# Rows of h1 from a DMA crossbar transpose of 16-bit halves in a fused state-space and feed-forward layer

## The diff under test

The eight TensorE transposes of h1_t are left out. After h1_hi, ScalarE copies h1_t as 16-bit words into h1_halves, first all low halves, then all high halves. SyncE waits for it and issues one DMA transpose of the 128 x 2048 halves into h1_turned. At the place of the copy out of PSUM, ScalarE weaves the halves back into the 32-bit words of h1. TensorE no longer waits for that copy before it turns h2, and the scratch size given to the DMA is set to 1024.

```diff
+        h1_halves, h1_turned = sb("h1_halves", [P, 2, L], U16), sb("h1_turned", [P, 2 * NB, P], U16)
...
+        def halves_of(words):
+            return words.bitcast(U16).rearrange("p (l r) -> p r l", r=2)
...
+            def turn_h1(t):
+
+                sp.wait_ge(S["h1cut"], t + 1)
+                sp.sem_inc(S["h1go"], 1)
+                sp.dma_start_transpose(h1_turned[:, :, :], h1_halves[:, :, :].rearrange("p r l -> p (r l)"))\
+                    .then_inc(S["h1turn"], 16)
+
+            turn_h1(0)
             sp.wait_ge(S["x_t"], 1)
             load_x(3, 1)
+            turn_h1(1)
+            turn_h1(2)
...
                 if more:
                     sp.wait_ge(S["x_t"], t + 1)
                     load_x(t + 3, 1 - par)
+                if not (isinstance(t, int) and t + 2 > TILES):
+                    turn_h1(t + 2)
                 sp.wait_ge(S["fin"], NC * t + NC)
                 store(t, par)
...
-                    for k in range(NB):
-                        last = pe.transpose(p_b[:, k * P:(k + 1) * P], h1_t[:, k, :], ident)
-                    last.then_inc(S["h1row"], 1)
                 if nxt:
+                    pe.sem_inc(S["x_go"], 1)
...
-                    pe.wait_ge(S["h1_sb"], t + 1)
...
                 act.activation(h1_hi[:, :, :], h1_t[:, :, :], ACT.Copy).then_inc(S["h1hi"], 1)
+                act.activation(h1_halves[:, :, :], halves_of(h1_t[:, :, :].rearrange("p k c -> p (k c)")), ACT.Copy)\
+                    .then_inc(S["h1cut"], 1)
...
-                    act.wait_ge(S["h1row"], t + 1)
+                    act.wait_ge(S["h1turn"], 16 * (t + 1))
                     if feed:
                         act.wait_ge(S["h2_s"], 2 * t)
-                    act.activation(h1[:, :], p_b[:, :], ACT.Copy).then_inc(S["h1_sb"], 1)
+                    act.activation(halves_of(h1[:, :]), h1_turned[:, :, :].rearrange("p (r k) c -> p r (k c)", r=2), ACT.Copy)\
+                        .then_inc(S["h1_sb"], 1)
...
-    nc = _bacc.Bacc("TRN2", target_bir_lowering=False, num_devices=1)
+    nc = _bacc.Bacc("TRN2", target_bir_lowering=False, num_devices=1, dynamic_dma_scratch_size=1024)
```

More of the change, by code:

```diff
@@ L10 @@
 I32 = mybir.dt.int32
+U16 = mybir.dt.uint16
 ALU = mybir.AluOpType
@@ L153, in build @@
                  "angles waves turn_low power_done x_sw x_t g_prod g_done g_hi_s g_split q_done q_hi_s q_split "
-                 "h1T h1_t h1hi h1lo h1row h1_sb mvar1 rs1 y_mm h2_s h2T h2hi h2lo mvar2 rs2 h2b "
+                 "h1T h1_t h1hi h1lo x_go h1cut h1go h1turn h1_sb mvar1 rs1 y_mm h2_s h2T h2hi h2lo mvar2 rs2 h2b "
                  "ar_mm base0 gated hwT hw_split u_done u_hi_s u_split t_sum_s0 t_sum_s t_sum_hi_s t_sum_done ld_bias o_mm fin").split()
```

## The computation

```python
h = s4d_kernel(log_dt, x, B, inv_A_real, A_imag, 1024)       # [64, 128, 1024]
h = concatenate([broadcast(cls_tok), h], axis=1)             # [64, 129, 1024]
h = h + s4_convolution(layernorm(h), ...)                    # "h1" -> "h2", causal, along the 1024
h = h + ffn(layernorm(h), W_base, b_base, W_router, b_router, lora_A, lora_B)
# ffn: x @ W_base.T + b_base, plus LoRA experts weighted by sparsemax(x @ W_router.T + b_router)
```

## Baseline

| | before |
|---|---|
| median of 3 runs | 1645.74 us |
| span of the profiled execution | 1642.7 us |
| PE (TensorE) busy | 1581.3 us, 96% |
| DVE (VectorE) busy | 1204.6 us, 73% |
| POOL (GpSimd) busy | 958.3 us, 58% |
| ACT (ScalarE) busy | 481.2 us, 29% |
| PE in the chain that ended last | 94% |
| DMA queue of the loads and stores | 45.53 MB, 10.9% of 16 engines |
| mean granted TensorE clock | 0.992 |

### Its profile

One profiled execution on the slowest core, in us unless ns is written; L12 is line 12 of the kernel. 1 busy time (PEld: TensorE's weight loads), 2 busy tenths in 40 slices (PEclk: granted clock), 3 DMA queues, 4 the chain that ended last, 5 costly groups with the idle time before them and its releaser, 6 DMA issues.

```text
span 1642.7 us, 28002 instructions
## 1 busy us (share of the span) xinstructions
PE 1581.3 (96%) x9834; PEld 1518.7 (92%) x9834; DVE 1204.6 (73%) x2514; ACT 481.2 (29%) x760; POOL 958.3 (58%) x1209
## 2 busy tenths in 40 slices
PE   2589999999999999999999999999999999999998
PEld 1579999999999999999999999999999999999998
DVE  5777777777777777777777778777777777787774
ACT  2632323232232323232322323232323222222220
POOL 1376566655656565666556565656665665656550
PEclk9889999999999999999999999999999999999999
DMA  4200101100110111011001101110111011011101
GB/s 94 93 2 23 30 14 29 29 19 24 29 29 14 29 29 29 14 29 29 21 22 29 29 14 29 29 29 14 29 29 25 19 29 29 14 29 29 29 13 39
DMA packets 28181, 45.75 MB, mean 28 GB/s; under 512 B 13618, under 2 KB 18107, under 8 KB 28164
## 3 DMA queue, kind: packets, MB, share of 16 engines
q1 hardware_dynamic: 28164, 45.53, 10.9%
HBM read 11.69 MB, written 33.82 MB: 28 GB/s over the span
## 4 chain that ended last, share of the span: by engine, by line
PE 94%; DVE 2%; DMA 1%; ACT 1%; issue 0%; SPq 0%; DVEq 0%
PE p_f L371 19%; PE p_f L373 19%; PE p_f L372 19%; PE p_a L371 9%; PE p_a L372 8%; PE p_a L373 8%; PE p_b L486 4%; PE p_b L517 4%; PE p_a L392 2%; PE p_x L490 1%; PE p_x L372 1%; PE p_x L371 1%; PE p_x L373 1%; DMA g_b<-in_k_half 1%; PE p_x L491 0%
## 5 line engine op out<-in xcount | busy, mean ns | idle before, releaser
L371 PE MATMUL p_f<-wa_hi,h_hi 128*128 128x386 f32 (+1 forms) x1560 | 536.7, 344 | 0.0
L373 PE MATMUL p_f<-wa_hi,h_lo 128*128 128x386 f32 (+1 forms) x1560 | 530.5, 340 | 0.0
L372 PE MATMUL p_f<-wa_lo,h_hi 128*128 128x386 f32 (+1 forms) x1560 | 530.0, 340 | 0.0
L371 PEld LDWEIGHTS p_f<-wa_hi,h_hi 128*128 128x128 f32 x1560 | 294.2, 189 | 5.0
L372 PEld LDWEIGHTS p_f<-wa_lo,h_hi 128*128 128x128 f32 x1560 | 295.6, 189 | 2.6
L373 PEld LDWEIGHTS p_f<-wa_hi,h_lo 128*128 128x128 f32 x1560 | 294.8, 189 | 0.0
L765 POOL TENSOR_TENSOR power<-wave,size 128x128 f32<-128x128 f32 x64 | 60.4, 944 | 292.4 <-ACT wave L577 292.4
L810 POOL TENSOR_TENSOR g_a<-g_a,g_b 128x1024 f32<-128x1024 f32 x64 | 153.4, 2397 | 112.0 <-DVE g_b L1046 112.0
L825 POOL TENSOR_TENSOR h_bias<-h,biases 128x1024 f32<-128x1024 f32 x65 | 154.9, 2383 | 93.0 <-DVE h L1112 93.0
L1068 DVE SCALAR_TENSOR_TENSOR res<-p_f,rstd,res 128x250 f32<-128x250 f32 x65 | 31.1, 478 | 201.6 <-PE p_f L373 201.6
L1033 DVE BATCH_NORM_STATS2 st<-h 128x6 f32<-128x512 f32 x260 | 166.6, 683 | 4.0 <-ACT h L665 1.8
(11 more groups left out here) (177 smaller groups left out, 3265.8 us busy)
## 6 DMA issues: line engine op xcount, KB each, us to landing
out<-res SPq DMA_DIRECT2D x129, 256.0 KB, 3.1
res<-in_L_ffn_W_base SPq DMA_DIRECT2D x8, 512.0 KB, 3.5
x_in<-in_x SPq DMA_DIRECT2D x64, 64.0 KB, 2.7
biases<-in_L_ffn_lora_A SPq DMA_DIRECT2D x8, 64.0 KB, 3.1
h<-in_L_ffn_lora_B SPq DMA_DIRECT2D x1, 512.0 KB
h_t<-kpad SPq DMA_DIRECT2D x1, 512.0 KB, 5.2
biases<-in_L_ffn_b_base SPq DMA_DIRECT2D x1, 512.0 KB, 3.0
g_a<-in_k_half SPq DMA_DIRECT2D x1, 256.0 KB
```

The source lines that it names most:

```text
L371: pe.matmul(o, x_hi, y_hi, start=start, stop=False)
L372: pe.matmul(o, x_hi, y_lo, start=False, stop=False)
L373: return pe.matmul(o, x_lo, y_hi, start=False, stop=stop)
```

## Forecast, written ahead of the run

The prediction took TensorE to bound the loop: 0.87 us saved a step over 65 steps is 57 us, the replacement hidden in idle time, so 1645.7 - 57 = 1589 us, with a range of 1583 to 1720 us.

## On the chip

Run time went down by 2.8%.

| | before | after |
|---|---|---|
| median of 4 runs | 1645.78 us | 1598.47 us |
| range of the runs | 1644.43 to 1647.01 | 1597.78 to 1599.93 |
| span of the profiled execution | 1642.7 us | 1595.8 us |
| PE busy | 1581.3 us | 1530.8 us |
| ACT busy | 481.2 us | 694.2 us |

The ratio is 0.9716, 95% interval 0.9702 to 0.973: 47.3 us less, where the forecast had 57 us.

What follows compares the result with a forecast made beforehand.

Steps and rivals of the forecast that it cites:

- 57 us: Whole loop: gain forecast from dropping the eight h1 transposes on TensorE, 0.87 us a step over 65 steps.
- the replacement would run in idle time: Loop, ScalarE: the extra work of the new path, 65 x 2.8 us, was claimed to fall in idle time.
- an allowance of 6.8 us: Between the cut's end near 812.1 and the second copy's latest start at 818.9: 6.8 us left for the DMA transpose.
- some 8 us could pass after the cut before TensorE waited: Slack behind the cut: about 8 us before TensorE waits, 9 us before the gain is gone.
- each of the two copies of 2048 halves takes 1.9 us: ScalarE's two new copies: 1.9 us each, estimated at 0.83 ns an element from copies of 1024 and 256 elements.
- a step without the eight should be 0.87 us shorter if nothing else turns late: TensorE in each step: leaving out the eight h1 transposes saves their 0.87 us, since everything behind them follows in order.
- The sum: Forecast total for the kernel: 65 steps' gain of 57 us taken from 1645.7 us, giving 1589 us.

## Review

### Why the prediction was right, and 10 us too hopeful

The kernel went from 1645.78 to 1598.47 us, a ratio of 0.9716 (0.9702 to 0.973), where 1589 us were forecast. The main cause of the gain is that TensorE, which bounds each of the 65 steps, is rid of its eight transposes of h1: with these left out and only a plain copy of h1_t to h1 in their place (so that the rows of h1 are not tokens), the kernel took 1595.75 us and had the same step of 22.965 us as with the whole change (23.747 before).

- That the replacement would run in idle time was right. The cut, the DMA transpose and the weaving, added to the kernel before beside its TensorE transposes, left the step at 23.747 us and moved the time by 1.7 us (ratio 1.001, 1.0001 to 1.002). The transpose landed 4.3 us after its issue, against a plain 512 KB transfer's 3.4 us and an allowance of 6.8 us.
- That some 8 us could pass after the cut before TensorE waited holds as far as it was tried: with two transposes in a row ScalarE could start weaving only 7 us after the end of the cut, at 804.60 where the cut had ended at 797.64, and a step rose by 0.015 us. Where the loss begins was not tried.
- That each of the two copies of 2048 halves takes 1.9 us was right for the cut (1.894 us) and wrong for the weaving (2.553 us). It cost nothing in the loop, since VectorE was busy with the products of g until then.
- The step that failed is "a step without the eight should be 0.87 us shorter if nothing else turns late", with all 65 steps counted in full. The sum noted that h2 was ready 0.33 us before TensorE took it, but used that only as room for a late transpose, and not as what limits the gain itself. TensorE's way from the low-rank products of one step to the h2 transposes got 0.87 us shorter; VectorE's and GpSimd's way over the same stretch kept its work and could give up only its idle time. It runs: finish the result, products of g (from which the next h1 is made), GpSimd's sum g_a, ScalarE's g_hi, GpSimd's g_lo, then the two additions of h2. In every second step VectorE's idle time ahead of the products of g fell from 0.64 to 0.21 us, so this way got 0.43 us shorter; the room at h2 gave another 0.27 (0.33 us before, 0.06 after). That makes 0.70 of the 0.87 us, and TensorE left a gap of 0.34 us where its products otherwise start every 0.18: in the step shown in the profile VectorE finishes h2 at 808.46 and TensorE takes it at 808.52. In the other steps the idle time fell from 0.70 us to nothing, which was enough, and TensorE left no gap.
- What ties h2 to GpSimd is no wait in the program: the one such wait there, for GpSimd's rstd, had ended 1.5 us before the additions began (804.45 against 805.95). The first addition of h2 reads both operands from SBUF and did not end while g_lo ran. In both traces h2 was finished 1.2 us after g_lo's end, in each of the 64 steps that have a g_lo: 805.36 after 804.15 before the change, 808.46 after 807.26 with it. With g_lo cut to 64 columns the two additions took 1.41 us instead of 2.51, TensorE no longer waited for h2 in the loop, a step took 22.867 us, and the kernel 1592.44 us. The wait for h2 thus costs some 6.0 us; a step without it is 0.880 us shorter than before, as forecast. The Trainium skill, page "SBUF — State Buffer", section "Who interferes with whom", states the contention: "A DVE instruction with two SBUF inputs contends with a GpSimd instruction that reads SBUF". The trace agrees, and shows the other side too: the two instructions just before, each with one operand in PSUM, took 0.42 and 0.41 us while g_lo ran, as they did with g_lo cut short.
- The rest of what is missing (57 us less 46.9 by the spans of the profiled runs, 47.3 by the medians) is the start. Counted in full, three steps there should have brought 2.6 us; at the third step's h2 the changed kernel was 1.8 us late instead, 4.4 us in all. Three effects can be seen there: the cut stands ahead of the last weight rounding on ScalarE and puts the first wave 2.1 us later (83.45 against 81.39); VectorE waits for the first rows of h1; and in the first step TensorE has no feed-forward to work on, so that the chain to h2 ends last whatever TensorE saves. With the transposes left out and only the plain copy in their place the third step was 0.75 us late too, its first h1_t coming 2.3 us later (78.90 against 76.65), still ahead of the new path; so how the 4.4 us divide is open.

### What to carry to other kernels

Work taken from the engine that bounds a step shortens the step only as far as the next chain that closes over the same stretch lets it: before the sum, find the wait that had the least room (here 0.3 us at h2), and ask whether its chain shrinks as well and how much idle time it has to give up (here 0.43 or 0.70 us). The detour over a DMA and a little used engine cost nothing in this loop, its data being ready before they were used; what it cost lay at the start. Where one engine holds another without a semaphore, the profile shows it as an instruction whose length varies (here 0.75 us alone, 1.4 to 1.9 us in the loop beside the other engine); that length belongs in the chain.

### What the runs showed of the hardware that was not expected

- Direction matters for 16-bit words with a step: ScalarE reading 2048 halves at a step of two words and writing them packed took 1.894 us, writing them at that step 2.553 us.
- One crossbar transpose of 512 KB held SyncE for 1.87 us and landed in 4.3 us; a second one right behind it held SyncE for 2.57 us and landed 4.9 us after its own issue. The packets under 512 B rose from 13618 to 148818, 2080 for each transpose.
